# The last expert pair's sums: VectorE's addition in SBUF, or an accumulating DMA from Pool

### Which function is being tuned?

```python
h = tok(x, W, b)                                   # 32 x 49 x 256
h = h + attn(layernorm(h), ...)
# mixture of experts on x3 = layernorm(h); 32 routed experts and 2 shared, inner width 128
g = silu(einsum('th,eih->tei', x3, w_gate))
u = einsum('th,eih->tei', x3, w_up)
routed = einsum('tei,ehi->th', g * u * combine[:, :, None], w_down)
shared = silu(x3 @ sh_gate.T) * (x3 @ sh_up.T) @ sh_down.T
return h + routed + shared
```

### Which lines change?

In the last pair VectorE copies the eight PSUM halves (four blocks, two halves) to SBUF tiles of their own, `last_down`, and counts each copy. SyncE stores the blocks of `token_store` to the output once the sums of the pair before the last are in them. Pool, behind its own work, waits for the store of a block and the copy of a half and then issues an indirect DMA that adds the half to the 128 rows of the output it belongs to; the row numbers come from an iota that Pool makes at its start. The program ends when all eight have landed. In the last pair TensorE's wait before blocks 2 and 3 is counted in copies, not in blocks.

```diff
--- before.py
+++ after.py
@@ -109,6 +109,7 @@
         tab_k = sb("powers_k", CH * KCOLS)
         work = sb("work", 2 * GROUPS * QCOLS + GROUPS * KCOLS + 2 * BT + BT + GROUPS * P + BT)
         small = sb("small", 96)
+        row_ids = sb("row_ids", BLOCKS * KD, I32)
         rt = sb("router", 7 * GE + 9 * GG + 4 * GROUPS)
 
         def cut(t, at, n):
@@ -141,6 +142,7 @@
         x3_ch, at = cut(work, at, KD * BT)
         comb_sb, at = cut(work, at, BT)
         comb_sb = comb_sb[0:2 * EXPERTS, :]
+        last_down = [[work[:, (KD * b + m) * BT:(KD * b + m + 1) * BT] for m in range(KD)] for b in range(BLOCKS)]
 
         at = CH * TOKENS // 2
         patch_raw = [None, None]
@@ -230,7 +232,9 @@
         s_wsplit_lo = sem("wsplit_lo")
         s_weighted_done = sem("weighted_done")
         s_added = sem("added")
-        s_out_done = sem("out_done")
+        s_out_first = [sem(f"out_first_{b}") for b in range(BLOCKS)]
+        s_out_added = [[sem(f"out_added_{b}_{m}") for m in range(KD)] for b in range(BLOCKS)]
+        s_out_rows = sem("out_rows")
         s_h_copied = sem("h_copied")
         s_tokw_hi = sem("tokw_hi")
         s_tokw_lo = sem("tokw_lo")
@@ -410,10 +414,13 @@
             comb_ahead(PAIRS - 2, range(BLOCKS))
             comb_ahead(PAIRS - 1, range(2))
             for b in range(BLOCKS):
-                sp.wait_ge(s_added, BLOCKS * (PAIRS - 1) + b + 1)
+                sp.wait_ge(s_added, BLOCKS * (PAIRS - 2) + b + 1)
                 sp.dma_start(out[:, b, :], token_store[:, b * GROUPS * D:b * GROUPS * D + KD * BT]
-                             ).then_inc(s_out_done, 16)
-            sp.wait_ge(s_out_done, 16 * BLOCKS)
+                             ).then_inc(s_out_first[b], 16)
+            for b in range(BLOCKS):
+                sp.wait_ge(s_out_first[b], 16)
+                for m in range(KD):
+                    sp.wait_ge(s_out_added[b][m], 16)
 
 
         @block.tensor
@@ -697,10 +704,10 @@
                             (hi[:, cols[k]], lo[:, cols[k]], xn_at(0, k, b), xn_at(1, k, b), k == 0, k == KD - 1)
                             for k in range(KD)]).then_inc(ready, 1)
 
-            def expert_down(b, n, w, early=False):
+            def expert_down(b, n, w, early=False, added=None):
                 hi, lo = weight_parts(wbuf[w], PAIR_COLS)
                 if not early:
-                    pe.wait_ge(s_added, n - 1)
+                    pe.wait_ge(s_added, n - 1 if added is None else added)
                 for e in range(2):
                     pe.wait_ge(s_hid_hi, 2 * n + e + 1)
                     pe.wait_ge(s_hid_lo, 2 * n + e + 1)
@@ -718,7 +725,7 @@
                         expert_up(p, b + 1, n + 1, w)
                     elif not last:
                         expert_up(p + 1, 0, n + 1, 1 - w)
-                    expert_down(b, n, w)
+                    expert_down(b, n, w, added=BLOCKS * (PAIRS - 1) + 2 * (b - 1) if last and b >= 2 else None)
 
 
 
@@ -1081,6 +1088,11 @@
                 dve.tensor_tensor(lo[:, cols], raw[:, (1 - w) * PAIR_COLS:(2 - w) * PAIR_COLS][:, cols],
                                   hi[:, cols].bitcast(F32), ALU.subtract).then_inc(s_wsplit_lo, 1)
 
+            def copy_down(b, n):
+                dve.wait_ge(s_y_ready, n + 1)
+                for m in range(KD):
+                    dve.tensor_copy(last_down[b][m], bank[4 + 2 * (b % 2) + m][:, 0:BT]).then_inc(s_added, 1)
+
             def add_down(b, n, again=True):
                 dve.wait_ge(s_y_ready, n + 1)
                 if again:
@@ -1108,7 +1120,10 @@
                     hidden_units(b, n)
                     if b < 3 and not last:
                         split_third(p, b, w)
-                    add_down((b - 1) % BLOCKS, n - 1, again=not (after_shared and b == 0))
+                    if last and b >= 1:
+                        copy_down(b - 1, n - 1)
+                    else:
+                        add_down((b - 1) % BLOCKS, n - 1, again=not (after_shared and b == 0))
 
             pair(1, 1, after_shared=True)
             pair(2, 0)
@@ -1117,7 +1132,7 @@
                 pair(2 * q + 2, 0)
             pair(PAIRS - 2, 1)
             pair(PAIRS - 1, 0, last=True)
-            add_down(BLOCKS - 1, BLOCKS * PAIRS - 1)
+            copy_down(BLOCKS - 1, BLOCKS * PAIRS - 1)
 
 
         @block.scalar
@@ -1376,6 +1391,8 @@
                 split_high(hi, lo, src, done)
                 split_rest(hi, lo, src, done, count)
 
+            pool.iota(row_ids[:, :], pattern=[[1, BLOCKS * KD]], base=0, channel_multiplier=BLOCKS * KD
+                      ).then_inc(s_out_rows, 1)
             for k in range(KP):
                 pool.wait_ge(s_tokw_hi, k + 1)
                 pool.tensor_tensor(tok_lo[:, k * D:(k + 1) * D], tok_raw[:, k * D:(k + 1) * D],
@@ -1482,6 +1499,16 @@
                         pool.wait_ge(s_hidden_done, 2 * n - 1 + e)
                         pool.tensor_tensor(weighted[e], silu_g[e], comb[b % 2][:, e * BT:(e + 1) * BT],
                                            ALU.mult).then_inc(s_weighted_done, 1)
+            pool.wait_ge(s_out_rows, 1)
+            out_rows = out.rearrange("p b (m t) -> (p b m) t", m=KD)
+            for b in range(BLOCKS):
+                pool.wait_ge(s_out_first[b], 16)
+                for m in range(KD):
+                    i = b * KD + m
+                    pool.wait_ge(s_added, BLOCKS * (PAIRS - 1) + i + 1)
+                    pool.indirect_dma_start(out_rows, bass.IndirectOffsetOnAxis(ap=row_ids[:, i:i + 1], axis=0),
+                                            last_down[b][m], None, compute_op=ALU.add
+                                            ).then_inc(s_out_added[b][m], 16)
 
 
 # ---- launch: one core; the host only lays the inputs out ----
```

### What does the profiler show before the change?

One profiled execution on the slowest core, in us unless ns is written; L12 is line 12 of the kernel. 1 busy time (PEld: TensorE's weight loads), 2 busy tenths in 40 slices (PEclk: granted clock), 3 DMA queues, 4 the chain that ended last, 5 costly groups with the idle time before them and its releaser, 6 DMA issues.

```text
span 799.9 us, 16812 instructions
## 1 busy us (share of the span) xinstructions
PE 773.0 (97%) x5960; PEld 748.6 (94%) x5960; DVE 508.1 (64%) x1279; ACT 290.3 (36%) x567; POOL 255.7 (32%) x228
## 2 busy tenths in 40 slices
PE   6869999999999999998999999999999999999998
PEld 6759999999999999988999999999999999999997
DVE  5886767767777673489655555555555555555554
ACT  6562122122121225864333333333333333334332
POOL 5650220220214027715333333333333333333332
PEclk9999999999999999999999999999999999999999
DMA  7300000000003001001222232322322133322122
GB/s 264 131 27 2 27 18 11 26 4 23 0 0 106 2 2 40 1 2 46 86 100 101 64 106 107 103 64 96 100 100 100 64 106 105 104 70 90 61 61 100
DMA packets 25908, 52.37 MB, mean 65 GB/s; under 512 B 3344, under 2 KB 20624, under 8 KB 25872
## 3 DMA queue, kind: packets, MB, share of 16 engines
q1 hardware_dynamic: 25872, 51.90, 20.3%
HBM read 50.08 MB, written 1.81 MB: 65 GB/s over the span
## 4 chain that ended last, share of the span: by engine, by line
PE 86%; DVE 9%; ACT 1%; issue 1%; POOL 1%; DMA 1%; SPq 0%; DVEq 0%; ACTq 0%
PE bank L424 25%; PE bank L425 24%; PE bank L426 24%; PE bank L523 4%; PE bank L550 3%; PE bank L528 3%; PE bank L510 2%; DVE moving_parts L757 1%; DMA gated_heads<-in_w_tok 1%; DVE gated_heads L867 1%; DVE router L972 1%; POOL xn_lo L1392 1%; DVE small L844 0%; DVE router L984 0%; PE bank L457 0%
## 5 line engine op out<-in xcount | busy, mean ns | idle before, releaser
L1483 POOL TENSOR_TENSOR gated_heads<-gated_heads 128x392 f32<-128x392 f32 x128 | 132.0, 1032 | 274.5 <-ACT gated_heads L1304 274.3
L1069 DVE TENSOR_TENSOR gated_heads<-bank,gated_heads 128x392 f32<-128x392 f32 x136 | 76.7, 566 | 165.1 <-POOL gated_heads L1483 144.5
L424 PE MATMUL bank<-xn_hi,weights_even 128*128 128x392 f32 x416 | 144.4, 347 | 3.9 <-DVE gated_heads L1069 2.6
L425 PE MATMUL bank<-xn_hi,weights_even 128*128 128x392 f32 x416 | 141.8, 341 | 0.0
L426 PE MATMUL bank<-xn_lo,weights_even 128*128 128x392 f32 x416 | 141.0, 339 | 0.0
L424 PE MATMUL bank<-xn_hi,weights_odd 128*128 128x392 f32 x384 | 132.8, 346 | 0.6 <-DVE gated_heads L1069 0.6
L425 PE MATMUL bank<-xn_hi,weights_odd 128*128 128x392 f32 x384 | 130.8, 341 | 0.0
L426 PE MATMUL bank<-xn_lo,weights_odd 128*128 128x392 f32 x384 | 130.1, 339 | 0.0
L1304 ACT ACTIVATE gated_heads<-bank 128x392 f32<-128x392 f32 x136 | 67.4, 499 | 165.9 <-PE bank L426 165.8
L1309 ACT ACTIVATE moving_parts<-gated_heads 128x392 fp32r<-128x392 f32 x136 | 71.6, 529 | 98.8 <-DVE gated_heads L1069 98.8
L424 PEld LDWEIGHTS bank<-xn_hi,weights_even 128*128 128x128 f32 x416 | 78.1, 188 | 5.4 <-DVE gated_heads L1069 2.9
(11 more groups left out here) (147 smaller groups left out, 1379.9 us busy)
## 6 DMA issues: line engine op xcount, KB each, us to landing
gated_heads<-comb_dram SPq DMA_DIRECT2D x128, 196.0 KB, 3.3
weights_raw<-in_w_ffn SPq DMA_DIRECT2D x17, 768.0 KB, 5.7
weights_raw<-in_w_qkvg SPq DMA_DIRECT2D x8, 512.0 KB, 4.0
gated_heads<-in_patches SPq DMA_DIRECT2D x4, 588.0 KB, 6.3
gated_heads<-in_patches SPq DMA_DIRECT2D x4, 392.0 KB, 4.6
out_ch<-token_store SPq DMA_DIRECT2D x4, 392.0 KB, 2.3
weights_raw<-in_w_o SPq DMA_DIRECT2D x2, 512.0 KB, 5.8
gated_heads<-in_patches SPq DMA_DIRECT2D x4, 196.0 KB, 3.4
```

The source lines that it names most:

```text
L424: pe.matmul(dst, wl, xh, start=first, stop=False)
L425: pe.matmul(dst, wh, xh, start=False, stop=False)
L1069: dve.tensor_tensor(hidden[e], bank[2 * e + 1][:, 0:BT], silu_g[e] if shared else weighted[e], ALU.mult).then_inc(s_hidden_done, 1)
L1483: pool.tensor_tensor(weighted[e], silu_g[e], comb[b % 2][:, e * BT:(e + 1) * BT], ALU.mult).then_inc(s_weighted_done, 1)
```

### What were the times without the change?

| what | value |
|---|---|
| time, median of 2 runs | 802.14 us (801.50 to 802.78) |
| the profiled execution's own time | 801.63 us |
| its span in the trace | 799.9 us |
| granted TensorE clock, mean | 0.994 |
| PE, PEld busy | 773.0 us, 748.6 us (97%, 94%) |
| VectorE, ScalarE, Pool busy | 508.1, 290.3, 255.7 us (64%, 36%, 32%) |
| chain that ended last | PE 86%, VectorE 9% |
| HBM read, written | 50.08 MB, 1.81 MB |

### What was expected?

TensorE bounds the kernel up to its last matmul, then Pool's queue: 792.3 + 8 x 1.15 = 801.5 us, plus 2.3 to 3 us landing and 0.5 us closing, a span near 804.7 us; forecast time 807 us, range 802.5 to 816.

### What happened to the run time?

New time over old: 1.0116, so slower.

| | before | changed |
|---|---|---|
| time, median of 2 runs each | 802.14 us | 812.13 us |
| ratio, 95% interval | | 1.0116 (1.0071 to 1.0161) |
| the profiled execution's own time | 801.63 us | 811.73 us |
| its span | 799.9 us | 809.9 us |
| PE busy | 773.0 us | 771.6 us |

The kernel is slower by about 10 us, 1.2%. On another chip, in four runs against seven of the kernel before, the ratio was 1.0141 (1.0116 to 1.0166).

A forecast was written before the change was run, and what follows sets the result against it.

The forecast's parts named there:

- What bounds the kernel, and what the change can't gain: Up to the last matmul: TensorE bounds the kernel; VectorE's eight copies cost 0.52 us each like the additions, no gain.
- Where the time would go: At the end: Pool, free at 792.3 us, issues eight indirect DMAs in order; its queue, not data ready at 797.1 us, limits.
- The price of an issue: Pool's time per indirect DMA at the end: 1.0 to 1.5 us, likeliest 1.15 us, estimated from Pool's 1.03 us tile pass.
- the span that was worked out: Whole kernel: eighth issue leaves Pool at 801.5 us, then landing and closing; span near 804.7 us against 799.9 us.
- the terms of the sum: Kernel's end: Pool free at 792.3 us, eight issues of 1.15 us, landing of 2.3 to 3 us, closing of 0.5 us.
- The landing: After the eighth issue leaves Pool: 2.3 to 3 us as memory is read, added to and written, then 0.5 us of closing.

### Why was the prediction partly right?

**The main cause of the slower time is Pool's queue of indirect DMAs.** The kernel went from 802.14 to 812.13 us because eight issues, some 1.84 us apart, stood one behind the other after Pool's last multiplication: the last started 8.5 us after VectorE's last copy, where before a plain store followed the last addition at once. With six of them behind that multiplication, and two moved to an idle gap earlier, the tail fell from 13.5 to 9.7 us; with only two DMAs in all it was 7.2 us; before the change it was 2.8 us.

Of the 10.5 us by which the tail grew, some 6 us are the queue that the six DMAs of blocks 0 to 2 make (each tail is of one execution). The other 4.4 us are there even when only block 3's two DMAs are left: the second issue starts 2.5 us after the last copy, and the program ends 4.8 us after that start, where a plain store and the closing took 2.8 us. That version still took 807.74 us against 803.53 us, ratio 1.0057 (1.0035 to 1.0080).

**What bounds the kernel, and what the change can't gain: right.** The prediction had TensorE as the limit up to the last matmul and expected no gain from copies in place of additions. The copies took 1.04 us for two, like the additions, and PE was busy 771.6 us against 773.0 us.

**Where the time would go: right.** It said that Pool is free only after its last multiplication, at 792.3 us, that all eight issues follow in order, and that this queue and not the data sets the end. In the changed kernel's trace the multiplication ended at 791.81 us, the first issue started at 791.98 us, the other seven followed without a wait for data, and the chain of waits of the changed kernel ends in Pool's issues.

**The price of an issue: too small, and this is the step that failed.** With no row for such a DMA, the prediction took 1.15 us each, between 1.0 and 1.5 us, from Pool's pass over a tile. The traces show 1.54 us of work and 0.30 us until the next start, 1.84 us, which is above even the upper bound of 1.5 us. So the eighth left Pool at 806.61 us and not at 801.5 us, and that is all of the difference between the span that was worked out, 804.7 us, and 809.9 us. The forecast of 807 us was 5 us low for it. The measured 812.13 us lies in its range of 802.5 to 816 us, and within 2% of the time before, but not by the terms of the sum: with 1.5 us an issue and the longest landing, 3 us, they end at 792.3 + 12 + 3.5 = 807.8 us of span, some 810 us of time. What held the measured time was the room that the range left above them, for which the prediction gives no reason; that part was luck.

**Why it costs that much.** It is Pool's own time, not the transfers'. With half the bytes in each DMA the engines' work fell from 13 to 8 us and the issues stayed 1.84 us apart. With 32 rows in place of 128 an issue took 1.31 us instead of 1.54; without the addition (plain writes of the same rows) 0.96 us. The 90% share of the DMA engines in the stretch of the issues looked like a limit and was none. The number of packets doesn't explain it: 32 rows with the addition made 384 packets at 1.31 us an issue, 128 rows without it 512 at 0.96 us. Nor does a backlog of earlier DMAs, since the second of only two took 1.56 us, or VectorE's work beside it, since the issues that started after the last copy took the same 1.54 us. What Pool does in the 0.58 us that the addition adds was not tried.

**The landing: right.** After the eighth issue the prediction allowed 2.3 to 3 us of landing and 0.5 us of closing; it was 809.9 - 806.61 = 3.3 us. The Trainium skill (DMA: Bandwidth & Descriptors, "Anatomy of one DMA — SWDGE (gpsimd) path") fits a DMA of this path with 2.0 us plus its bytes over 436 per ns, 2.5 us for 0.2 MB as an estimate. As its fixed part holds setup and completion together, it is compared from the start of the issue: there the trace without the addition agrees, with 2.6 us; with the addition it was 4.3 to 4.4 us. The same section calls the generation of descriptors "small, variable"; here 96 more rows cost only 0.23 us, which agrees, but the issue as a whole held Pool for 1.54 us, and back to back it was that, not the landing, that set the end.

### What carries over to other kernels?

Work that is moved to another engine is worth only what the path's engine sheds, and it starts when the other engine's own queue lets it. VectorE's copies cost what its additions had cost, and Pool was busy until 5 us before the last data came, with 15 us of issues to do. Before several indirect DMAs are put at the end of a kernel, count them at what they cost Pool here, some 1.8 us each with an addition and 1.3 us without, set their sum against the time from Pool's last other work to the last data, and put what is ready early into Pool's earlier gaps; even then the last one lands later than a plain store.

### What did the hardware show that had not been expected?

- An accumulating indirect DMA of 128 rows held Pool for 1.54 to 1.58 us, of 32 rows for 1.31 us, of 128 rows of half the length for 1.54 us; without accumulation 0.96 us. The gap to an issue right behind was 0.30 us each time. The first issue of the kernel took longer, 1.71 us with 128 rows, whether it followed a multiplication or an idle wait of 5 us; a later one behind a multiplication took 1.58 us.
- With accumulation the eight DMAs made 1152 packets and 13 us of work for the 16 engines; without it 512 packets and 4 us, for the same 1.61 MB on the queue's line.
- From the start of the issue to the landing the median was 4.3 to 4.4 us with accumulation, 3.5 us with it on half the bytes, 2.9 us with it on 32 rows, 2.6 us without it. Less Pool's own part that leaves 2.8, 2.0, 1.6 and 1.6 us. A plain store of 0.4 MB from SyncE had taken 2.3 us.
- An issue that had waited for VectorE's first copy of two began 0.9 us after that copy's end, 0.46 us after the second's. This was seen once and not followed up.
- A multiplication on Pool that began while an issue was being finished took 1.49 us instead of 1.04 us.
